# Attention over a context, then a routed expert layer: the ranking block of the first expert unit placed one block later, its weight halves made ahead, the last batch's value products in place, and TensorE's unit loop in two levels

## The chip, the cores and the metric

One core of one Trainium2 chip runs the kernel. The metric is the device time of one execution in microseconds. The kernel before took 1887.73 us (the median of 3 runs, 1886.63 to 1888.45).

## The reference, cut to what matters

```python
# x 16 x 100 x 512, ctx 16 x 722 x 512; 16 heads of 32; 8 experts of 512 -> 2048 -> 512, the best 2 for each row
x = x + tanh(g_xattn) * attention(layernorm(x), ctx, ctx)      # wq, wk, wv, wo with biases
n = layernorm(x)
logits = n @ Wr + br
thresh = top_k(logits, 2)[0][:, 1:2]
weights = softmax(where(logits >= thresh, logits, -inf))
h = gelu(einsum('td,edh->eth', n, W1) + b1)
x = x + tanh(g_ffn) * einsum('etd,te->td', einsum('eth,ehd->etd', h, W2) + b2, weights)
```

All is float32. The kernel makes most products as three products of fp32r halves: high by high, low by high and high by low.

## The kernel before, in words

**Attention phase.** A loop over 16 batches. A batch has four groups (g = 0 to 3) of four heads. For each group TensorE broadcasts the row maxima ("bc", line 473), computes the scores (line 490), multiplies values by probabilities (`weigh_values`, line 505), sums the probabilities (`sum_probs`, line 515) and, for the next group, computes scores for the maxima (`max_heads`, line 463). In a middle batch the stretches between these steps are filled with projections of the next batch (`project`). In the last batch, kind "last", there is no next batch, so these stretches are empty. VectorE subtracts the maxima (`shifted`, line 862) into `prob`, ScalarE takes exponentials (line 723), and GpSimd sums the tiles (lines 1160 to 1162). `shifted` of a group overwrites `prob`; so it waits on `pv_read`, which `weigh_values` of the group before raises. For g = 0 and 1 that product is issued by TensorE in the next group, behind `scores(0, 1)`; for g = 2 it is issued at the end of the group itself.

**Tail of a batch.** The previous batch's rows go through an output product (line 525), a residual (line 922), layernorm statistics (lines 929, 930), four small GpSimd instructions (`power2`, lines 1174 to 1179), `ln2_apply` on ScalarE (line 745), transposes (line 532), the gate product (line 539), `gate` (lines 936 to 939), `gate_weights` (944 to 947), `positions` on TensorE (lines 546, 547), `choices`, `choose`, `slots_of`, `keep_choices` (953 to 981) and a scatter to `expert_slots` in DRAM from GpSimd's queue (line 1207).

**Between the phases.** For the last batch this tail has no attention work beside it. The order of each engine is written out by hand there, and interleaves the tail with "unit 0", the first 256 rows of expert 0. A unit has NJ = 16 blocks of 128 hidden columns. A block j needs: `high` (ScalarE, line 1442: the fp32r high half of a 128 x 1024 weight tile), `low` (GpSimd, line 1465: the low half), `first` (TensorE, line 1405, twelve matmuls), `gelu` (ScalarE, 1434), `split_h` (VectorE, 1455 and 1459), `second` (TensorE, 1417 to 1419, six matmuls for 256 rows). Blocks 0 to 3 get their halves in the last batch (`first_high`, `first_low`, lines 1374 and 1379). There are RING = 8 buffers for the halves, HRING = 4 for h and PH = 3 PSUM banks for `ph`. `high(8)` overwrites block 0's buffer, so it waits for `second(0)`.

**The ranking block.** When the last batch has been counted, VectorE works out how many rows each expert has and cuts them into units (`sizes_of_units`, lines 1002 to 1016), TensorE sums (lines 664, 665), VectorE ranks (`pick_units`, 1024 to 1026), TensorE picks (line 671), and VectorE writes the `table` (line 1142) that raises `table_ready`. SyncE waits for it before it loads unit 1's rows; GpSimd waits for it in its expert part, loads half of b2 (line 1697), and only behind that makes `low(9)` onwards.

**Expert phase.** TensorE finishes unit 0's blocks, transposes unit 1's rows, and then goes through units in a loop, `over_units`: three nested levels of 2, 4 and 5 with a read of the table and a branch in each, and in the innermost a body for 2 or for 3 tiles of 128 rows (`by_size`). All engines use the same loop. Ten units of the table are active here.

Of the kernel before, what the change touches and what calls it, by code (L numbers as in the profile page):

```python
# [10 lines left out]
E, HID = 8, 2048  # L11
# [4 lines left out]
P = 128  # L16
# [124 lines left out]
def attention_phase(nc, A, sems):  # L141
# [6 lines left out]
    with ExitStack() as ctx:  # L148
# [246 lines left out]
        def tensor(pe):  # L395
# [162 lines left out]
            def iteration(b, kind, par):  # L558
                more, prev = kind != "last", kind != "first"
                for g in range(NG):  # L560
                    G = NG * b + g
                    unit = pe_units(pe, b + 1, g // 2) if more else None
                    base = UK * (g % 2)

                    def next_max(j):
                        if g < NG - 1:
                            max_heads(G + 1, par, g + 1, j)
                        elif more:
                            max_heads(G + 1, 1 - par, 0, j, nxt=b + 1)

                    def project(stretch):
                        if more:
                            for at in range(sum(SHARES[g][:stretch]), sum(SHARES[g][:stretch + 1])):
                                unit(base + at // DC, (at % DC,))

                    scores(G, g, par, (0, 1))
                    if g in (1, 2):
                        weigh_values(b, G - 1, par, g - 1)
                    elif g == 0 and prev:
                        weigh_values(b - 1, G - 1, 1 - par, NG - 1)  # L580
                    if g or prev:
                        sum_probs(G - 1)
                    project(0)
                    scores(G, g, par, (2,))
                    if g == 0 and more:
                        x_transposes(b, kind, b + 1)
                    if g == 1 and prev:
                        gate_transposes(b, kind, b - 1)
                    if g == 2 and prev:
                        positions(b, kind, b - 1)  # L590
                    project(1)
                    next_max(0)
                    if g == 0:
                        if prev:
                            out_product(b, kind, b - 1)
                        else:
                            bias_product(b, kind)
                    if g == 1 and more:
                        q_product(b, kind, b + 1)
                    if g == 2 and more:  # L600
                        q_transposes(b, kind, b + 1)
                    project(2)
                    next_max(1)
                    if g == 1 and prev:
                        gate_product(b, kind, b - 1)
                    project(3)
                    if g == 2:
                        weigh_values(b, G, par, g)
                        project(4)
                    if g < NG - 1 or more:  # L610
                        broadcast_shift(b, kind, f"bc{g}", G + 1)
# [46 lines left out]
            unit0.first(pe, 0, 4, FIRST)  # L658
            unit0.second(pe, 0, 2, FIRST // P)
            unit0.first(pe, 0, 5, FIRST)  # L660

            pe.wait_ge(units_step, N_ACTIVE)
            active = unit_active()
            pe.matmul(pt[0:NU, P // 2:P // 2 + 1], tri[0:NU, 0:NU], active, start=True, stop=True)
            pe.matmul(pt[0:1, P // 2 + 1:P // 2 + 2], ones[0:NU, 0:1], active, start=True, stop=True).then_inc(t_ready, 1)
            unit0.second(pe, 0, 3, FIRST // P)
            unit0.first(pe, 0, 6, FIRST)

            pe.wait_ge(units_step, N_PICK)
            for k, values in enumerate((unit_v[:, 0:1], unit_v[:, 1:2], units[:, C_EXP:C_EXP + 1])):  # L670
# [3 lines left out]
        def scalar(act):  # L674
# [158 lines left out]
            unit0 = A["unit0"]  # L833
            for c in range(DC):
                unit0.x_high(act, 0, c)
            unit0.gelu(act, 0, 0, 0)
            unit0.high(act, 0, 4)
            ln2_apply(B - 1)
            unit0.gelu(act, 0, 0, 1)
            gate_copy(B, "epi", B - 1)  # L840
            unit0.high(act, 0, 5)
            unit0.gelu(act, 0, 0, 2)
            unit0.high(act, 0, 6)
            gate_exps(B - 1)

        def vector(dve):
# [287 lines left out]
            choose(chosen)  # L1134
            slots_of(chosen, B - 1)
            keep_choices(B - 1)
            s = sizes_of_units()
            unit0.split_h(dve, 0, 3)
            pick_units(s)
            unit0.split_h(dve, 0, 4)  # L1140
            dve.wait_ge(t_ready, t_index(B, "epi", "pos") + 3)
            dve.tensor_copy(A["table"][:, 0:3 * (NU + 1)].rearrange("p (k n) -> p k n", k=3)[:, :, 0:NU],
                            pt[0:1, P:P + 3 * NU].rearrange("p (k n) -> p k n", k=3)).then_inc(table_ready, 1)
# [1 line left out]
        def gpsimd(pool):  # L1145
# [38 lines left out]
            def power2(b):  # L1184
                power(b, ln2_step, N_LN2 * (b + 1), rs2, off2, mv2, ln2_pow, ln2_done)
# [68 lines left out]
            iteration(B - 2, "mid", 0)  # L1254
            iteration(B - 1, "last", 1)
            unit0 = A["unit0"]
            power2(B - 1)
            store_rows(B - 1)
            unit0.low(pool, 0, 4)
            unit0.low(pool, 0, 5)  # L1260
            unit0.low(pool, 0, 6)
            scatter(B - 1)
            unit0.low(pool, 0, 7)
            unit0.low(pool, 0, 8)

            pool.wait_ge(tie_known, 1)
            return pool.value_load(A["table"][0:1, T_TIE:T_TIE + 1], min_val=0, max_val=1)
# [4 lines left out]
def expert_phase(nc, A, sems):  # L1272
# [5 lines left out]
    with ExitStack() as ctx:  # L1278
# [71 lines left out]
        def by_size(eng, n, size, body):  # L1350

            with eng.If(size < 3):
                body(n, 2)
            with eng.If(size > 2):
                body(n, 3)
# [169 lines left out]
        def tensor(pe):  # L1525
            def body(n, size):
                u, cols = n + 1, size * P
                for j in range(NJ):
                    first(pe, u, j, cols)
                    if j == 2:  # L1530
                        more = following(pe, n)
                    if j >= 2:
                        second(pe, u, j - 2, size)

                with pe.If(more > 0):
                    transposes(pe, u + 1, (0, 1), NS)
                second(pe, u, NJ - 2, size)
                with pe.If(more > 0):
                    transposes(pe, u + 1, (2, 3), NS)
                second(pe, u, NJ - 1, size)  # L1540

            second(pe, 0, 4, FIRST // P)
            for j in range(7, NJ):
                first(pe, 0, j, FIRST)
                second(pe, 0, j - 2, FIRST // P)
            transposes(pe, 1, (0, 1), NS)
            second(pe, 0, NJ - 2, FIRST // P)
            transposes(pe, 1, (2, 3), NS)
            second(pe, 0, NJ - 1, FIRST // P)
            over_units(pe, lambda n, size: by_size(pe, n, size, body))  # L1550

        def scalar(act):
            def weights(u, j):

                if j + AHEAD < NJ:
                    high(act, u, j + AHEAD)
                elif j % 2 == 0:
                    high(act, u + 1, j + AHEAD - NJ)
                    high(act, u + 1, j + AHEAD - NJ + 1)

            def body(n, size):
                u, e = n + 1, entry(act, T_EXPERT, n, E - 1)
                more = following(act, n)
                for j in range(NJ):
                    gelu(act, u, e, j)
                    if j + AHEAD < NJ:
                        weights(u, j)
                    elif j % 2 == 0:
                        with act.If(more > 0):
                            weights(u, j)  # L1570
                with act.If(more > 0):
                    for c in range(DC):
                        x_high(act, u + 1, c)

            for j in range(3, NJ):
                gelu(act, 0, 0, j)
                weights(0, j)
                if j == 9:
                    act.wait_ge(table_ready, 1)
                    act.wait_ge(dispatched, 1)  # L1580
                    act.dma_start(b2[:, 0:quarter], A["b2"][0:quarter].partition_broadcast(P)).then_inc(b2_in, 16)
                    act.dma_start(b2[:, quarter:2 * quarter], A["b2"][quarter:2 * quarter].partition_broadcast(P)).then_inc(b2_in, 16)
            for c in range(DC):
                x_high(act, 1, c)
            over_units(act, body)
            with act.Fori(0, B // PLACES) as i:
                for k in range(PLACES):
                    act.wait_ge(pair_done, PLACES * i + k + 1)
                    act.dma_start(A["out"][bass.ds(PLACES * i + k, 1)].rearrange("b l d -> (b l) d"), y1[k]).then_inc(o_out[k], 16)
            for k in range(PLACES):  # L1590
                act.wait_ge(o_out[k], 16 * (B // PLACES))

        def vector(dve):
# [19 lines left out]

            dve.wait_ge(table_ready, 1)
            dve.memset(py[:, NS - 1, :], 0.0)
            for j in range(5, NJ):
                split_h(dve, 0, j)
            for c in range(DC):
                x_low(dve, 1, c)
# [20 lines left out]
        def gpsimd(pool, tie):  # L1640
# [54 lines left out]
                by_size(pool, n, size, lambda n, k: store(row, k))  # L1695

            pool.dma_start(b2[:, 2 * quarter:E * D], A["b2"][2 * quarter:E * D].partition_broadcast(P)).then_inc(y_out, 16)
            for j in range(9, NJ):
                low(pool, 0, j)
            for j in range(AHEAD):  # L1700
                low(pool, 1, j)
# [158 lines left out]
```

## Time and profile before

| What | us |
|---|---|
| Median of 3 runs | 1887.73 |
| Lowest and highest | 1886.63, 1888.45 |
| The profiled execution, its own time | 1885.03 |
| Its span, first to last instruction | 1883.5 |
| TensorE busy in it | 1745.4 (93%) |
| VectorE, ScalarE, GpSimd busy | 984.9, 842.9, 1060.9 |
| Mean granted TensorE clock, full speed being 1 | 0.962 |

Positions on the time axis count from the first instruction of the span. The last batch's group 0 begins near 1072, the last attention instruction ends near 1133, unit 0 runs from 1135 to 1207, the ten units of the loop from 1212 to 1834, and the gathers and sums that write the output from there to the end. In rows of the timeline, square brackets hold the idle time of the engine ahead of the row and what ended it.

### The profile page before, as it was taken

Reading aid. Unit: us, or ns where it says so; the run is one execution under the profiler, and the core shown is the slowest. Engines: PE = TensorE matmul, PEld = TensorE weight load, DVE = VectorE, ACT = ScalarE, POOL = GpSimd, SP = SyncE. Lnnn points to the kernel's source line nnn. Section 1 sums busy time; section 2 is a strip of 40 time slices with the busy share of each in tenths; the row PEclk is TensorE's granted clock in tenths of the full one; section 3 lists DMA queues with packets and bytes.
Section 4 is the critical chain, followed back from the end, with each engine's and each line's share of the span. In section 5 each row is a group of like instructions: output and inputs, shape, how many; then the busy total and the mean of one; then the engine's idle time right before and its main releaser. Section 6 shows DMA issues by size and latency. Waiting matters only on the chain.

```text
span 1883.5 us, 37415 instructions
## 1 busy us (share of the span) xinstructions
PE 1745.4 (93%) x13578; PEld 1429.9 (76%) x13579; DVE 984.9 (52%) x2158; ACT 842.9 (45%) x1477; POOL 1060.9 (56%) x787
## 2 busy tenths in 40 slices
PE   8999999999999999999999867899999999999990
PEld 7677777777767777777776645799999889998880
DVE  3566576666666657657666665323323342433424
ACT  4454554554544545454455434433333443534420
POOL 2355555464555555546556355655555575756864
PEclk9999999999999999999999967999999999999995
DMA  6223123123122222312312313544344454544545
GB/s 211 77 62 96 46 70 100 41 70 105 36 84 91 66 75 71 96 46 70 97 45 70 108 28 119 208 151 158 123 164 145 138 202 145 206 157 149 192 127 173
DMA packets 103283, 208.01 MB, mean 110 GB/s; under 512 B 11368, under 2 KB 62248, under 8 KB 102508
## 3 DMA queue, kind: packets, MB, share of 16 engines
q1 hardware_dynamic: 90220, 173.53, 28.2%
q0 software_dynamic: 10880, 28.34, 4.8%
q10 hardware_dynamic: 2048, 4.33, 0.7%
q8 instruction: 87, 1.43, 0.3%
q14 instruction: 48, 0.39, 0.1%
HBM read 148.60 MB, written 57.54 MB: 109 GB/s over the span
## 4 chain that ended last, share of the span: by engine, by line
PE 77%; DVE 9%; issue 6%; ACT 4%; DMA 2%; POOL 1%; SPq 1%; POOLq 0%; DVEq 0%; ACTq 0%
PE ph L1405 17%; PE py L1418 6%; PE py L1419 6%; PE py L1417 6%; PE psc L490 4%; PE po L505 4%; PE pa L380 4%; PE pa L388 3%; PE pt L525 3%; PE pa L381 3%; PE pa L382 3%; PE pa L390 3%; PE pa L389 3%; PE pt L438 2%; PE pm L490 2%
## 5 line engine op out<-in xcount | busy, mean ns | idle before, releaser
L1465 POOL TENSOR_TENSOR wl<-wraw,wh 128x1024 fp32r<-128x1024 f32 x172 | 408.8, 2397 | 153.2 <-ACT wh L1442 139.8
L723 ACT ACTIVATE prob<-prob,mkey 122x400 f32<-122x400 f32 x384 | 218.0, 620 | 202.5 <-DVE prob L862 202.2
L1455 DVE CAST hh<-ph 128x384 fp32r<-128x384 f32 (+1 forms) x176 | 96.0, 546 | 396.9 <-ACT ph L1434 396.4
L1160 POOL TENSOR_TENSOR acc<-prob 122x800 f32<-122x800 f32 x64 | 121.6, 1900 | 309.6 <-ACT prob L723 309.6
L1434 ACT ACTIVATE ph<-ph,b 128x384 f32<-128x384 f32 (+1 forms) x176 | 96.0, 545 | 370.9 <-PE ph L1405 370.9
L1405 PE MATMUL ph<-xh,wh 128*128 128x384 f32 (+1 forms) x704 | 225.9, 321 | 7.8 <-issue 7.8
L1405 PE MATMUL ph<-xh,wl 128*128 128x384 f32 (+1 forms) x704 | 225.1, 320 | 0.0
L1405 PE MATMUL ph<-xl,wh 128*128 128x384 f32 (+1 forms) x704 | 224.6, 319 | 0.0
L862 DVE TENSOR_TENSOR prob<-psc,shift 122x400 f32<-122x400 f32 x256 | 134.6, 567 | 149.3 <-PE po L505 143.8
L380 PE MATMUL pa<-ch,wkh 128*128 128x366 f32 x512 | 189.7, 371 | 12.1 <-DVE kl L872 7.7
L880 DVE CUSTOM_DVE_ANT_0 junk<-pm,mrow 100x732 bf16<-100x732 f32 x128 | 117.9, 921 | 151.2 <-PE psc L463 116.2
L1417 PE MATMUL py<-wh,hh 128*128 128x512 f32 x464 | 184.7, 398 | 0.5 <-DVE hl L1459 0.5
L1418 PE MATMUL py<-wl,hh 128*128 128x512 f32 x464 | 183.8, 396 | 0.0
L1419 PE MATMUL py<-wh,hl 128*128 128x512 f32 x464 | 183.7, 396 | 0.0
L1442 ACT ACTIVATE wh<-wraw 128x1024 fp32r<-128x1024 f32 x172 | 178.5, 1049 | 0.0
L381 PE MATMUL pa<-cl,wkh 128*128 128x366 f32 x512 | 169.9, 332 | 0.0
L382 PE MATMUL pa<-ch,wkl 128*128 128x366 f32 x512 | 169.0, 330 | 0.0
L734 ACT ACTIVATE diag<-ident,mx 100x100 fp32r<-100x100 f32 x256 | 93.5, 376 | 164.5 <-DVE mx L880 163.0
L388 PE MATMUL pa<-wvh,ch 128*122 128x512 f32 x384 | 161.7, 421 | 0.3 <-ACT vv L699 0.3
L390 PE MATMUL pa<-wvl,ch 128*122 128x512 f32 x384 | 151.4, 394 | 0.0
L389 PE MATMUL pa<-wvh,cl 128*122 128x512 f32 x384 | 151.1, 393 | 0.0
L1405 PEld LDWEIGHTS ph<-xh,wh 128*128 128x128 f32 x704 | 134.9, 192 | 17.0 <-issue 9.7
(195 smaller groups left out, 3934.6 us busy)
## 6 DMA issues: line engine op xcount, KB each, us to landing
wraw<-in_W SPq DMA_DIRECT2D x176, 512.0 KB, 4.5
expert_slots<-zero SPq DMA_DIRECT2D x32, 1024.0 KB, 9.4
craw<-in_ctx SPq DMA_DIRECT2D x16, 732.0 KB, 6.3
craw<-in_ctx SPq DMA_DIRECT2D x16, 712.0 KB, 5.4
xr<-expert_slots SPq DMA_DIRECT2D x10, 768.0 KB
expert_slots<-y POOLq DMA_DIRECT2D x7, 768.0 KB, 4.0
xn<-in_x SPq DMA_DIRECT2D x16, 200.0 KB
x<-in_x SPq DMA_DIRECT2D x16, 200.0 KB
```

The costliest lines, as they stand in the source:

```text
L380: pe.matmul(o, wh, ch[half][:, c, :], start=(c == 0), stop=False)
L381: pe.matmul(o, wh, cl[half][:, c, :], start=False, stop=False)
L382: last = pe.matmul(o, wl, ch[half][:, c, :], start=False, stop=(c == DC - 1))
L388: pe.matmul(o, xh, wvh[:, c, :], start=(c == 0), stop=False)
L389: pe.matmul(o, xl, wvh[:, c, :], start=False, stop=False)
L390: last = pe.matmul(o, xh, wvl[:, c, :], start=False, stop=(c == DC - 1))
L723: act.activation(prob[0:KT, t, :], prob[0:KT, t, :], ACT.Exp, bias=mkey[:, bass.ds(NT * b + t, 1)], scale=SCALE).then_inc(p_ready, 1)
L1405: last = pe.matmul(ph[j % PH][:, 0:cols], w, x[:, c, 0:cols], start=(k == 0), stop=(k == 3 * DC - 1))
L1417: pe.matmul(py[:, k, :], h_h, wh[j % RING][:, 1, :], start=a, stop=False)
L1418: pe.matmul(py[:, k, :], h_h, wl[j % RING][:, 1, :], start=False, stop=False)
L1419: last = pe.matmul(py[:, k, :], h_l, wh[j % RING][:, 1, :], start=False, stop=b)
L1465: pool.tensor_tensor(wl[j % RING][:, :, :], wraw[(j // 2) % RAW][:, :, j % 2, :], f32(wh[j % RING][:, :, :]), ALU.subtract).then_inc(e_lo, 1)
```

## The change

It has five parts. (1) In the last batch, `weigh_values` of groups 0 and 1 is issued at the end of the group itself. (2) ScalarE makes `high` of blocks 4 to 7 in one go ahead of the first gelu; GpSimd makes `low` of blocks 4 to 6 ahead of `power2`, and that of 7 between the store of rows and the scatter; `low(8)` moves behind `table_ready`. (3) TensorE's sums, VectorE's `sizes_of_units`, `pick_units` and TensorE's picks each come one block later in unit 0. (4) Behind a gelu of unit 0 ScalarE makes the half of block j + 5 in place of j + 4. (5) TensorE's unit loop has two levels, 8 by 5; other engines keep three.

```diff
@@ tensor, iteration
-                    if g in (1, 2):
+                    if g in (1, 2) and more:
                         weigh_values(b, G - 1, par, g - 1)
...
+                    if g == 2 or g < 2 and not more:
+                        weigh_values(b, G, par, g)
                     if g == 2:
-                        weigh_values(b, G, par, g)
                         project(4)
@@ tensor, between the phases
             unit0.first(pe, 0, 5, FIRST)
+            unit0.second(pe, 0, 3, FIRST // P)
+            unit0.first(pe, 0, 6, FIRST)
             pe.wait_ge(units_step, N_ACTIVE)
...
-            unit0.second(pe, 0, 3, FIRST // P)
-            unit0.first(pe, 0, 6, FIRST)
+            unit0.second(pe, 0, 4, FIRST // P)
+            unit0.first(pe, 0, 7, FIRST)
             pe.wait_ge(units_step, N_PICK)
@@ scalar, between the phases
+            for j in range(AHEAD, RING):
+                unit0.high(act, 0, j)
             unit0.gelu(act, 0, 0, 0)
-            unit0.high(act, 0, 4)
             ln2_apply(B - 1)
             unit0.gelu(act, 0, 0, 1)
             gate_copy(B, "epi", B - 1)
-            unit0.high(act, 0, 5)
             unit0.gelu(act, 0, 0, 2)
-            unit0.high(act, 0, 6)
             gate_exps(B - 1)
@@ vector, between the phases
             keep_choices(B - 1)
+            unit0.split_h(dve, 0, 3)
             s = sizes_of_units()
-            unit0.split_h(dve, 0, 3)
+            unit0.split_h(dve, 0, 4)
             pick_units(s)
-            unit0.split_h(dve, 0, 4)
+            unit0.split_h(dve, 0, 5)
@@ gpsimd, between the phases
+            for j in range(AHEAD, RING - 1):
+                unit0.low(pool, 0, j)
             power2(B - 1)
             store_rows(B - 1)
-            unit0.low(pool, 0, 4)
-            unit0.low(pool, 0, 5)
-            unit0.low(pool, 0, 6)
+            unit0.low(pool, 0, RING - 1)
             scatter(B - 1)
-            unit0.low(pool, 0, 7)
-            unit0.low(pool, 0, 8)
@@ expert phase, tensor
-            second(pe, 0, 4, FIRST // P)
-            for j in range(7, NJ):
+            second(pe, 0, 5, FIRST // P)
+            for j in range(8, NJ):
...
-            over_units(pe, lambda n, size: by_size(pe, n, size, body))
+            with pe.Fori(0, E) as i:
+                with pe.If(entry(pe, T_SIZE, i * ROUNDS, NS) > 0):
+                    with pe.Fori(0, ROUNDS) as k:
+                        n = i * ROUNDS + k
+                        size = entry(pe, T_SIZE, n, NS)
+                        with pe.If(size > 0):
+                            by_size(pe, n, size, body)
@@ expert phase, scalar
                 gelu(act, 0, 0, j)
-                weights(0, j)
+                if j + 5 < NJ:
+                    high(act, 0, j + 5)
+                elif j >= NJ - AHEAD:
+                    weights(0, j)
@@ expert phase, vector
-            for j in range(5, NJ):
+            for j in range(6, NJ):
                 split_h(dve, 0, j)
@@ expert phase, gpsimd
-            for j in range(9, NJ):
+            for j in range(RING, NJ):
                 low(pool, 0, j)
```

## Rows read from the trace of the kernel before

**Rows 1.** Page: busy time (us, share, instructions), and the chain that ended last.

```profile
PE 1745.4 (93%) x13578; PEld 1429.9 (76%) x13579; DVE 984.9 (52%) x2158; ACT 842.9 (45%) x1477; POOL 1060.9 (56%) x787
...
PE 77%; DVE 9%; issue 6%; ACT 4%; DMA 2%; POOL 1%; SPq 1%; POOLq 0%; DVEq 0%; ACTq 0%
```

**Rows 2.** Windows: stretch, length, busy (count) of PE, PEld, DVE, ACT, POOL; PE clock; DMA share, GB/s.

```profile
1112.60:1143.30 30.70, 19.12 (x171) 12.37 (x172) 17.29 (x47) 12.15 (x22) 17.61 (x11) 0.50 0.29 99
...
1150.10:1156.90 6.80, 6.80 (x30) 6.22 (x29) 3.75 (x5) 3.83 (x5) 6.78 (x4) 0.51 0.30 75
...
1167.20:1174.10 6.90, 3.66 (x13) 2.96 (x14) 4.75 (x8) 0.00 (x0) 2.66 (x2) 0.51 0.45 152
```

**Rows 3.** Timeline of PE in the last batch: start us, us, engine, line, operation.

```profile
1090.24 0.45 PE L473 MATMUL pt<-diag,onesr 100*128 100x400 f32 x1 [3.09 <-ACT diag L734]
...
1092.08 2.20 PE L505 MATMUL po<-prob,vv 122*32 122x100 f32 x48
...
1102.24 1.50 PE L539 MATMUL pt<-wr,x2t 128*100 128x8 f32 x8
1104.73 0.70 PE L473 MATMUL pt<-diag,onesr 100*128 100x400 f32 x1 [0.99 <-ACT diag L734]
```

**Rows 4.** Timeline of DVE in the last batch.

```profile
1094.38 1.06 DVE L862 TENSOR_TENSOR prob<-psc,shift 122x400 f32<-122x400 f32 x2 [3.67 <-PE po L505]
...
1109.99 1.06 DVE L862 TENSOR_TENSOR prob<-psc,shift 122x400 f32<-122x400 f32 x2 [4.88 <-PE po L505]
```

**Rows 5.** Timeline of DVE between the phases.

```profile
1145.45 0.69 DVE L929 BATCH_NORM_STATS2 st<-x 100x6 f32<-100x512 f32 x1
...
1153.83 3.59 DVE L939 TENSOR_SCALAR sel<-lg,m 100x8 f32<-100x8 f32 x1
...
1162.20 0.15 DVE L1002 TENSOR_REDUCE prob<-seen 40x1 f32<-40x8 f32 x1
...
1164.72 5.16 DVE L1016 TENSOR_TENSOR unit_v<-prob 40x1 f32<-40x1 f32 x1
```

**Rows 6.** Line 939 in the whole trace: count, shortest, median and longest in ns.

```profile
L939 DVE TENSOR_SCALAR sel<-lg,m x16: 219/222/3590, 154.7 to 1153.8; 100x8 f32<-100x8 f32 x16
```

**Rows 7.** Timeline of POOL between the phases.

```profile
1138.57 1.27 POOL L1191 TENSOR_TENSOR x<-x,gbo 100x512 f32<-100x512 f32 x1
1146.80 0.26 POOL L1174 TENSOR_SCALAR off<-mv 100x1 f32<-100x1 f32 x1 [6.96 <-DVE mv L930]
...
1150.35 7.04 POOL L1465 TENSOR_TENSOR wl<-wraw,wh 128x1024 fp32r<-128x1024 f32 x3
...
1165.18 4.68 POOL L1465 TENSOR_TENSOR wl<-wraw,wh 128x1024 fp32r<-128x1024 f32 x2
1177.25 0.63 POOL L1697 DMA_DIRECT2D b<-in_b  x1 [7.39 <-issue]
1177.89 21.27 POOL L1465 TENSOR_TENSOR wl<-wraw,wh 128x1024 fp32r<-128x1024 f32 x9
```

**Rows 8.** Timeline of PE in unit 0 and at the loop's entry.

```profile
1157.80 0.32 PE L547 MATMUL pt<-sel,ones 100*100 100x8 f32 x2
...
1169.94 0.29 PE L664 MATMUL pt<-prob,tri 40*40 40x1 f32 x2 [6.08 <-DVE unit_v L1016]
...
1175.47 0.23 PE L671 MATMUL pt<-prob,units 40*1 40x40 f32 x2
1175.63 0.50 PE L1417 MATMUL py<-wh,hh 128*128 128x512 f32 x1
...
1178.56 0.40 PE L1417 MATMUL py<-wh,hh 128*128 128x512 f32 x1
...
1212.52 0.68 PE L1405 MATMUL ph<-xh,wh 128*128 128x384 f32 x1 [5.77 <-issue]
```

**Rows 9.** Timeline of PE at the sixth unit of the loop.

```profile
1536.53 0.43 PE L1405 MATMUL ph<-xh,wh 128*128 128x384 f32 x1 [1.54 <-issue]
```

**Rows 10.** DMA queue that brings instructions, from 1206 to 1213 us: packets, MB, share.

```profile
q8 instruction: 1, 0.02, 0.9%
```

## The prediction

> **What bounds the kernel now.** The page comes first: TensorE is busy for 93% of the span and carries 77% of the chain that ended last [rows 1]. Its matmuls can't be made fewer by this change, so the gain must come from places where TensorE stands still or runs at half clock. The ten units of the loop leave no such place but one. The change touches the stretch from 1072 to 1213 us, where the last batch and its tail have too little work beside them.
>
> I read that stretch by windows, for the clock. TensorE is granted 1.2 GHz (0.50) from 1112.6 to 1143.3, and again in shorter stretches behind gaps [rows 2]. Then the timelines, engine by engine. Three waits stand out. VectorE's `shifted` waits 3.67 and 4.88 us for `weigh_values` [rows 4]. TensorE waits 6.08 us for `sizes_of_units` [rows 8]. At the loop's entry TensorE is idle for 5.77 us that nothing in the profile releases [rows 8].
>
> **Part 1, values in place.** Group 1 first. `weigh_values` of group 0 moves ahead of the broadcast at 1090.24, into 3.09 us of idle time [rows 3]; it takes at most 2.2 us there, so it costs nothing. Behind the broadcast nothing then holds `shifted` but the first scores, which end near 1091.3, so it starts at 1091.35 in place of 1094.38 [rows 4]: 3.0 us sooner. What is late next is GpSimd, which lays out the next queries at 1095.3 behind a `low`, 2.35 us long; `max_heads`, now at 1095.4, only just meets it. Group 2: the gate product now ends at 1103.74 - 3.0 = 1100.7, the 2.2 us product follows it [rows 3], and the broadcast goes out at 1102.9, where without the product it would be 1104.73 - 3.0 = 1101.7. Its scores let `shifted` start 2.0 us later, at 1104.95 in place of 1109.99 [rows 4]. So the batch ends **5.0 us** sooner. Bounds: 3.0 (group 2 gives back all it gains) and 3.67 + 4.88 = 8.5 (all waiting goes). I take 5.0, since the broadcast's delay is read from the rows.
>
> **Part 2, the halves.** The rows show why VectorE was late. `sel` on 100 x 8 elements takes 0.22 us in the median of 16 and 3.59 us here [rows 6]; it ends at 1157.42, with GpSimd's streak of three `low` (1150.35 + 7.04) [rows 5, 7]. L1016 on 40 elements takes 5.16 us and ends at 1169.88, with the next streak (1165.18 + 4.68) [rows 5, 7]. Both streaks leave these places. The Trainium skill, "SBUF — State Buffer", section "Who interferes with whom", states the rule: a VectorE instruction with two SBUF inputs, or in a two-port mode, fully blocks while GpSimd holds the shared ports. By that rule the trace agrees, at 3.59 us against 0.22.
>
> The three `low` now start when the residual bias ends, at 1139.84, and end at 1139.84 + 7.04 = 1146.9 [rows 7]. `power2` started at 1146.80 [rows 7], so it moves by 0.1 to 0.2 us: nothing. Beside the streak lie line 922 and the 0.69 us of statistics [rows 5], which never met a busy GpSimd in 16 batches, so their cost is open: from 0 to 1.4 us, if they too wait for 1146.9. I take 0, since VectorE's other instructions with one SBUF input (line 862) keep their time beside a busy GpSimd. ScalarE's four `high` fill some 4 us in which it waits for the first gelu's input. `low(7)` ends at 1152.7, a microsecond ahead of `sel`. SyncE's two last pairs of weights go out sooner, and nobody waits for them.
>
> **Part 3, the ranking.** On the old time axis: `positions` ends at 1158.1 whatever happens on VectorE, since TensorE reaches it only then [rows 8]. `choices` to `keep_choices` take 2.8 us, to 1161.1; `split_h(3)` goes to 1162.0; `sizes_of_units`, 2.7 us without its blocked end [rows 5], to 1164.7. TensorE ends `first(5)` at 1169.94 - 6.08 = 1163.9 [rows 8], the next matmul could start 0.2 sooner (they overlap), and `second` and `first` together take 1178.56 - 1175.63 = 2.9 us [rows 8]. So `second(3)` and `first(6)` go to 1166.6: no wait, the 6.08 us are gone. `second(4)`, `first(7)` and the picks end at 1170.1, in place of 1175.7 [rows 8]. `second(5)` is 1.4 more, to 1171.5. Then a **new wait**: `first(8)` needs `low(8)`, which now stands behind `table_ready` and the load of b2. From the picks to the end of that `low` it takes 1177.89 - 1175.6 + 2.35 = 4.6 us [rows 7, 8], so 1174.8; TensorE waits 3.3 us. Before, `first(8)` started one `second` behind 1178.56, at 1179.96 [rows 8]. So **5.2 us**; bounded by 1.9 (twice that wait) and 8.5 (none). After it `low` at 2.35 us a block stays ahead of TensorE's 2.82.
>
> **Clock.** The gap of 6.08 us was followed by 1.2 GHz to 1174.1, of which TensorE worked 3.3 us, so it lost 1.6 [rows 2, 8]. The new gap can bring 6.8 us of 1.2 GHz, all of it with work, as the one at 1150.1 did [rows 2]: 3.4 lost. So **+1.8**. Bounds: one such dip less elsewhere, -3.4, or one more, +3.4.
>
> **Part 5, the loop.** TensorE's entry passes three levels and shows 5.77 us idle [rows 8]; the step to the sixth unit passes two and shows 1.54 [rows 9]. One level is thus worth at most the 4.23 between, which holds also what only an entry has; a third of 5.77 is 1.9. I take **1.9**, bounded by 0 and 4.2. In that gap one 16 KB piece of instructions arrives [rows 10]. The Trainium skill, "Runtime: NRT & Kernel Launch", section "Instruction fetch mechanics", says that a taken branch out of the pages held forces a fetch before going on; by that the body's fetch stays and the level would give near 0. Part 4 keeps `high` ahead of `low`, at no cost.
>
> **Sum.** -5.0 - 5.2 + 1.8 - 1.9 = -10.3. The profiled execution's own 1885.03 would become 1874.7. The median of the runs is 2.7 above it, and I forecast from the median: 1887.73 - 10.3 = **1877.4 us**. Everything behind (units at 100% TensorE, then the gathers) only shifts, since no weight load is waited for there.
>
> **Rivals.**
> - *No new wait*: GpSimd comes to `low(8)` in time, the clock holds. For it: the b2 load takes only 0.63 us [rows 7]. Against: the order puts it behind the table. Time: 1877.4 - 3.3 - 3.4 = 1870.7. Chance 0.12.
> - *The port moves the stall*: the statistics block behind the three `low` (+1.4), and TensorE, idle longer ahead of the transposes, gets a further dip (+3.4): 1882.2. For it: two instructions on VectorE did block. Chance 0.15.
> - *The entry is a fetch*: no gain from the loop, perhaps another piece on the way: 1879.3 to 1881. For it: rows 10. Against: the sixth unit's gap comes without any entry to new code. Chance 0.13.
> - *Slower*: the new loop exposes each unit's step, at TensorE's sequencer. Eight boundaries show no gap now, and one shows 1.54 [rows 9]; the loop's price would show in each. Beyond (10.3 + 3.8) / 8 = 1.8 us a boundary the kernel is slower by over 0.2%. At 2.0 each: 1893. Against: the innermost level is the same as before, with one index term less. Chance 0.05.
> - The forecast's own case, 0.55.
>
> **How the numbers follow.** 0.2% is 3.8 us, about what a measurement here can tell. Faster by more means below 1884.0: the forecast, the first rival, most of the second and third, 0.86. Within 0.2%: their upper ends, 0.09. Slower: 0.05. The range goes from the first rival's 1871 to 1883.5, which takes in the second's and the third's; what lies beyond is a dip more or less and the slower case, 2 in 10.
>
> **What would show each step.** Right: `shifted` in groups 1 and 2 without a wait on po; `sel` near 0.22 us and L1016 near 0.15; no wait at L664; a wait of about 3 us at `first(8)` with GpSimd's `low(8)` just ended; an entry gap near 3.9 us. Wrong: a BATCH_NORM_STATS2 above 0.69; L664 still waiting; an entry gap of 5 or more; gaps between units.

## The result, and the profile after

The changed kernel took 1873.92 us (median of 5 runs, 1872.19 to 1878.86) against 1886.63 (5 runs): ratio 0.9936, 95% interval 0.9920 to 0.9952, or 12 us less by that ratio. Measured again later in six runs on one chip, the ratio was 0.9945 (0.9923 to 0.9967), or 10.4 us, with a median of 1877.21. The forecast was 10.3 us less, to 1877.4.

The page of the profiled execution (1872.19 us, span 1870.7 in place of 1883.5): busy us, share and instructions by engine, and the granted clock in 40 slices.

```profile
PE 1741.5 (93%) x13578; PEld 1427.4 (76%) x13579; DVE 976.7 (52%) x2158; ACT 842.4 (45%) x1477; POOL 1059.9 (57%) x787
...
PEclk9999999999999999999999968899999999999995
```

TensorE is as busy as before [rows 1]. So I read the timelines of the same stretch, TensorE's first. Lines of the code have moved by up to ten.

```profile
1093.11 0.45 PE L473 MATMUL pt<-diag,onesr 100*128 100x400 f32 x1 [1.92 <-ACT diag L737]
...
1103.79 2.23 PE L505 MATMUL po<-prob,vv 122*32 122x100 f32 x48
1105.95 0.70 PE L473 MATMUL pt<-diag,onesr 100*128 100x400 f32 x1
...
1147.60 0.56 PE L532 MATMUL pt<-ident,xn 100*128 100x100 f32 x4 [3.27 <-ACT xn L748]
...
1153.10 0.32 PE L547 MATMUL pt<-sel,ones 100*100 100x8 f32 x2
...
1161.90 0.23 PE L667 MATMUL pt<-prob,tri 40*40 40x1 f32 x2
...
1165.33 0.23 PE L674 MATMUL pt<-prob,units 40*1 40x40 f32 x2
...
1170.14 0.58 PE L1406 MATMUL ph<-xh,wh 128*128 128x256 f32 x1 [3.00 <-POOL wl L1466]
...
1204.04 0.68 PE L1406 MATMUL ph<-xh,wh 128*128 128x384 f32 x1 [5.57 <-issue]
...
1526.87 0.44 PE L1406 MATMUL ph<-xh,wh 128*128 128x384 f32 x1 [1.47 <-issue]
```

The row at 1161.90 has no wait, where 6.08 us stood [rows 8]. A wait of 3.00 us for GpSimd's half now stands at 1170.14. The last two rows are the loop's entry and its sixth unit: their gaps are nearly those of before [rows 8, 9].

VectorE: `shifted` in groups 1 and 2 of the last batch, the statistics, `sel`, and the end of `sizes_of_units`.

```profile
1094.50 1.06 DVE L864 TENSOR_TENSOR prob<-psc,shift 122x400 f32<-122x400 f32 x2 [0.92 <-PE psc L490]
...
1108.27 1.06 DVE L864 TENSOR_TENSOR prob<-psc,shift 122x400 f32<-122x400 f32 x2 [3.04 <-PE psc L490]
...
1142.29 0.69 DVE L931 BATCH_NORM_STATS2 st<-x 100x6 f32<-100x512 f32 x1
...
1150.99 0.22 DVE L941 TENSOR_SCALAR sel<-lg,m 100x8 f32<-100x8 f32 x1
...
1159.69 0.14 DVE L1018 TENSOR_TENSOR unit_v<-prob 40x1 f32<-40x1 f32 x1
```

It now waits for the scores (psc), no longer for the value product (po) [rows 4]; 3.59 and 5.16 us [rows 5] have become 0.22 and 0.14. GpSimd:

```profile
1138.06 7.06 POOL L1466 TENSOR_TENSOR wl<-wraw,wh 128x1024 fp32r<-128x1024 f32 x3
1145.21 0.26 POOL L1177 TENSOR_SCALAR off<-mv 100x1 f32<-100x1 f32 x1
...
1167.10 0.62 POOL L1707 DMA_DIRECT2D b<-in_b  x1 [7.76 <-issue]
1167.73 23.53 POOL L1466 TENSOR_TENSOR wl<-wraw,wh 128x1024 fp32r<-128x1024 f32 x10
```

The streak of three ends at 1145.12, and `power2` starts behind it without idle time, although the statistics' last instruction ended at 1143.32.

**A ledger by intervals.** Absolute positions mislead here. The last batch's first broadcast is at 1075.45, against 1072.43, though nothing before it was changed. So I measure between events that both traces have:

| Interval on TensorE | Before | After | Difference | After, second trace |
|---|---|---|---|---|
| Start to the last batch's first broadcast | 1072.43 | 1075.45 | +3.0 | 1075.86 |
| To its last broadcast | 47.90 | 43.37 | -4.5 | 45.03 |
| To its last value product | 11.08 | 10.87 | -0.2 | 11.08 |
| To `positions` (second matmul) | 26.39 | 23.41 | -3.0 | 23.41 |
| To `first(8)` | 22.16 | 17.04 | -5.1 | 17.05 |
| To the end of unit 0 | 26.79 | 28.33 | +1.5 | 28.26 |
| Gap at the loop's entry | 5.77 | 5.57 | -0.2 | 5.51 |
| Loop to the last store of y | 626.39 | 625.10 | -1.3 | 625.14 |
| Gathers and output | 44.59 | 41.56 | -3.0 | 47.03 |

The sum is -12.8, the difference of the spans. The last column is the same changed kernel, profiled again (`e11_changed_again` below; span 1878.4). The later traces tell which of these differences stay. The first to the last broadcast took 41.4 to 45.0 us in the twelve traces with the values in place (mean 43.6), against 47.90 and 47.70 in the two without. `positions` to `first(8)` took 17.04 to 17.08 in all eight that have the new wait, and from there to the end of unit 0 it was 28.3 to 29.5. The gathers took 40.9 to 47.0 us in the thirteen traces other than that of the kernel before, although their code is the same in all: the -3.0 there is spread, and not the change. The other intervals are looked at below.

### The profile page after: what moved, and what is told of

The parts are those of the page before. It is cut to its first block, busy times and chain, and to the rows that moved or that the text cites. A ratio compares the mean times of both kernels' runs of the same rounds, so it can differ in the third digit from the quotient of the medians.

```text
span 1870.7 us, 37428 instructions
## 1 busy us (share of the span) xinstructions
PE 1741.5 (93%) x13578; PEld 1427.4 (76%) x13579; DVE 976.7 (52%) x2158; ACT 842.4 (45%) x1477; POOL 1059.9 (57%) x787
## 4 chain that ended last, share of the span: by engine, by line
PE 77%; DVE 8%; issue 6%; ACT 4%; DMA 2%; POOL 2%; SPq 1%; DVEq 0%; POOLq 0%; ACTq 0%
PE ph L1406 18%; PE py L1419 6%; PE py L1420 6%; PE py L1418 6%; PE psc L490 4%; PE pa L380 4%; PE po L505 4%; PE pa L388 3%; PE pa L381 3%; PE pa L382 3%; PE pt L525 3%; PE pa L390 3%; PE pa L389 3%; PE pt L438 2%; PE pm L490 2%
## 5 line engine op out<-in xcount | busy, mean ns | idle before, releaser
L1406 PE MATMUL ph<-xh,wh 128*128 128x384 f32 (+1 forms) x704 | 225.8, 321 | 10.4 <-issue 7.5
```

The costliest lines, as they stand in the source:

```text
L1406: last = pe.matmul(ph[j % PH][:, 0:cols], w, x[:, c, 0:cols], start=(k == 0), stop=(k == 3 * DC - 1))
```

## The experiments

Each is timed against the kernel before on the same chip; a difference in us below is what its ratio makes of the median of before, and intervals come from its trace. A diff is against the changed kernel where nothing else is said. Parts alone first.

**Three loop levels again** (part 5 undone).

```diff
-            with pe.Fori(0, E) as i:
-                with pe.If(entry(pe, T_SIZE, i * ROUNDS, NS) > 0):
...
+            over_units(pe, lambda n, size: by_size(pe, n, size, body))
```

> The changed kernel with TensorE's unit loop back in three levels. Theory A (a level costs nearly nothing; the entry gap went only from 5.77 to 5.57 us and the sixth unit's from 1.54 to 1.47): gaps of 5.6 to 5.8 and 1.5, time within 1 us of the changed kernel apart from the spread, so some 12 us under the kernel before. Rival B (the prediction's: a level is worth 1.9 us): gap 7.5, time 1.9 us above the changed kernel.

Ratio 0.9969 (0.9954 to 0.9983), median 1879.13 of 9 runs; its own profiled execution took 1872.56. Entry gap:

```profile
1203.70 0.68 PE L1406 MATMUL ph<-xh,wh 128*128 128x384 f32 x1 [5.78 <-issue]
```

The gap at the sixth unit is 1.55. By these traces a level is worth 0.2 us at the entry and 0.1 at the sixth unit; by the medians it would be 5. That had to be measured side by side:

> The changed kernel itself, to be read beside the others of this call. 11 to 13 us below the kernel before.

> The changed kernel with three levels again, beside the changed kernel on the same chip. Theory A (the level costs 0.3 us, and the first measurement's 5 us between the two was spread): within 1.5 us of the changed kernel. Rival B (a level costs more than its gaps show): 3 to 5 us above it.

The same two kernels on the same chip, six runs each: 0.9945 (0.9923 to 0.9967) with two levels, 0.9947 (0.9927 to 0.9967) with three. So the 5 us was spread (and the changed kernel's 10.4 us fell a little short of the 11 to 13 that I expected). In this second pair the entry gap is 5.51 us with two levels and 5.45 with three, so even the 0.2 us was spread; the sixth unit's is 1.47 and 1.55 again. Part 5 is worth nothing that can be measured. Runs of one kernel spread over 10 us or more here (1871.78 to 1884.89 for the changed one), so an interval in a trace tells more than a median of few.

**Values in place alone** (part 1; the diff is against the kernel before).

```diff
-                    if g in (1, 2):
+                    if g in (1, 2) and more:
...
+                    if g == 2 or g < 2 and not more:
+                        weigh_values(b, G, par, g)
                     if g == 2:
-                        weigh_values(b, G, par, g)
```

> The kernel before with only the last batch's value products in place. Theory A (the part is worth 4.6 us by itself, read from the two traces): the last product of the last batch starts 4.6 us sooner against its own batch start, and the whole time falls by 4 to 6 us. Rival B (TensorE's clock gives part of it back: denser work shifts which stretches run at 1.2 GHz): the trace shows the 4.6, but the time falls by 1 to 3 or by 7 to 8.

Ratio 0.9965 (0.9950 to 0.9980): 6.6 us less, above Theory A's 4 to 6 and below the rival's 7, with an interval that takes in both. First to last broadcast 43.37 us, the changed kernel's own figure. What is left of the old order shows where it bites, in the rows of TensorE and then of VectorE:

```profile
1153.85 0.34 PE L546 MATMUL pt<-sel,tri 100*100 100x8 f32 x2 [2.76 <-DVE sel L940]
1166.31 0.29 PE L665 MATMUL pt<-prob,tri 40*40 40x1 f32 x2 [4.70 <-DVE unit_v L1017]
```

```profile
1148.95 4.85 DVE L940 TENSOR_SCALAR sel<-lg,m 100x8 f32<-100x8 f32 x1
...
1161.10 5.16 DVE L1017 TENSOR_TENSOR unit_v<-prob 40x1 f32<-40x1 f32 x1
```

In the kernel before, TensorE came to `positions` late, at half clock, just when the blocked `sel` ended, and didn't wait [rows 2, 8]. Here it came at full clock, and waited 2.76 us. The blocked `sel` and the slow clock hid each other.

**Ranking and halves alone** (parts 2 to 4, without 1 and 5).

```diff
-                    if g in (1, 2) and more:
+                    if g in (1, 2):
...
-                    if g == 2 or g < 2 and not more:
-                        weigh_values(b, G, par, g)
                     if g == 2:
+                        weigh_values(b, G, par, g)
...
-            with pe.Fori(0, E) as i:
...
+            over_units(pe, lambda n, size: by_size(pe, n, size, body))
```

> The kernel before with the moved low and high halves and the ranking one block later, without the values in place and with three loop levels. Theory A: the wait for the unit sizes (6.08 us) is gone, a wait of 3.0 us on the low half of block 8 takes its place; 5 to 9 us below the kernel before, depending on one stretch at 1.2 GHz. Rival B (the two parts only pay together, since both remove the same idle time): under 3 us.

Ratio 0.9978 (0.9963 to 0.9992): 4.2 us less, a little under Theory A's 5 to 9, above the rival's 3. The broadcasts are 47.70 us apart as before; the new wait is there to the hundredth, and the entry gap, at 6.99 us, is the longest seen:

```profile
1179.51 0.58 PE L1405 MATMUL ph<-xh,wh 128*128 128x256 f32 x1 [3.00 <-POOL wl L1465]
...
1216.03 0.68 PE L1405 MATMUL ph<-xh,wh 128*128 128x384 f32 x1 [6.99 <-issue]
```

6.6 + 4.2 = 10.8, between the two measurements of the whole, 10.4 and 12.1: the parts add up within the intervals.

**The new wait taken away.** `low(8)` goes ahead of the table, behind VectorE's unit sizes:

```diff
             scatter(B - 1)
+            pool.wait_ge(units_step, N_ACTIVE)
+            unit0.low(pool, 0, RING)
...
-            for j in range(RING, NJ):
+            for j in range(RING + 1, NJ):
```

> The changed kernel with the low half of block 8 ahead of the table, behind a wait of GpSimd for the end of the unit sizes. Theory A: GpSimd makes it from about 1160 to 1162.4 in idle time, VectorE's ranking is not touched, the 3.0 us wait of TensorE at block 8 is gone and with it the stretch at 1.2 GHz behind it (1.7 us): 3 to 5 us below the changed kernel. Rival B (the unit 1 rows or the next halves become what ends the wait): the wait moves, under 1 us.

Ratio 0.9925 (0.9900 to 0.9950). The wait went from 3.00 to 0.26:

```profile
1175.92 0.39 PE L1408 MATMUL ph<-xh,wh 128*128 128x256 f32 x1 [0.26 <-POOL wl L1468]
```

From the picks to the end of unit 0 it takes 29.00 us, where the changed kernel took 33.14: 4.1 less, which is 2.7 of the wait and 1.4 of the stretch at 1.2 GHz behind it, absent here. The next run has the same `low` without the guard (the diff is against the one just shown):

```diff
             scatter(B - 1)
-            pool.wait_ge(units_step, N_ACTIVE)
             unit0.low(pool, 0, RING)
```

> The same low half directly behind the scatter, without that wait. Theory A (VectorE with two SBUF inputs waits for a busy GpSimd): it starts near 1159.3, L1018 (40 elements, 0.14 us now) ends only with it near 1161.7, TensorE's sum comes late by 0 to 0.3 us, so the time is that of the guarded one within 1 us, but L1018 takes about 2 us. Rival B (the ranking is not held up): L1018 stays at 0.14 us.

Ratio 0.9932 (0.9911 to 0.9952). VectorE was blocked, but at another instruction than I had named, line 1014 with 40 x 13 elements and two inputs in SBUF; first its row, then GpSimd's:

```profile
1161.47 3.11 DVE L1014 SCALAR_TENSOR_TENSOR prob<-units,prob 40x13 f32<-40x13 f32 x1
```

```profile
1162.08 2.46 POOL L1467 TENSOR_TENSOR wl<-wraw,wh 128x1024 fp32r<-128x1024 f32 x1
```

It takes 0.23 us elsewhere in the same trace, and here it ends with the `low`, although the trace shows it starting 0.6 us ahead of that. From `positions` to the picks it is 13.73 us against the guarded 12.25 and the changed kernel's 12.23, so the guard is worth 1.5 us of this interval (the whole times, 0.9925 and 0.9932, don't tell the two apart): why the changed kernel keeps GpSimd idle there, and what that idleness need not cost.

**`power2` sooner.**

```diff
-            for j in range(AHEAD, RING - 1):
+            for j in range(AHEAD, RING - 2):
                 unit0.low(pool, 0, j)
             power2(B - 1)
             store_rows(B - 1)
+            unit0.low(pool, 0, RING - 2)
             unit0.low(pool, 0, RING - 1)
```

> The changed kernel with the low half of block 6 behind the store of rows in place of ahead of power2. Theory A: power2 starts 0.3 us behind the statistics, 1.6 us sooner; the two halves behind the store then end near 1152, and the selection (0.22 us now) blocks until they end if it starts before: net gain 0 to 1.6 us. Rival B (the block costs more than is gained): 0 to 2 us slower than the changed kernel, with L941 at 1 to 2 us.

Ratio 0.9919 (0.9891 to 0.9947) from 4 runs. `power2` starts 0.3 us behind the statistics, but two `low` now reach into `sel`:

```profile
1152.83 2.54 DVE L941 TENSOR_SCALAR sel<-lg,m 100x8 f32<-100x8 f32 x1
```

TensorE waits 0.46 us for it. From the last value product to `positions`: 22.66 against 23.41, a net gain of 0.75 us of the 1.6.

**The loop's gaps.** First the order of the two bodies, then the number of levels.

```diff
-                            by_size(pe, n, size, body)
+                            with pe.If(size > 2):
+                                body(n, 3)
+                            with pe.If(size < 3):
+                                body(n, 2)
```

> The changed kernel with the body for three tiles written ahead of the one for two, in TensorE's loop. Rival B (the 5.57 us at the loop's entry is mostly the fetch of code behind a far branch; the first unit has three tiles): the gap falls by 1 to 3 us. Theory A (it is the sequencer's reads and branches): the gap stays between 5.3 and 5.8 us.

One execution, 1873.84 us. All but 0.65 us of the gap at the entry is gone, more than either theory allowed, and another has come, at the second unit:

```profile
1198.59 0.44 PE L1406 MATMUL ph<-xh,wh 128*128 128x384 f32 x1 [0.65 <-issue]
...
1272.22 0.68 PE L1406 MATMUL ph<-xh,wh 128*128 128x384 f32 x1 [5.18 <-issue]
```

The first unit has three tiles. With the body for two written first, TensorE has to jump over it at the entry; with the body for three first, it jumps over the other one at the end of the first unit. Each order pays some 5 us, once, at the first jump across a body that has not run. Of the queue that brings instructions, the stretch from 1266 to 1273 us of this kernel shows

```profile
q8 instruction: 3, 0.05, 3.7%
```

and the same stretch of the changed kernel no piece at all; there one piece arrives in the entry's gap, at 1201.2, and the next as it ends, at 1204.3. The Trainium skill, "Runtime: NRT & Kernel Launch", section "Instruction fetch mechanics", says that a taken branch out of the pages held forces a fetch. The traces agree with that rule; it gives no price, and here it is about 5 us.

```diff
-            with pe.Fori(0, E) as i:
-                with pe.If(entry(pe, T_SIZE, i * ROUNDS, NS) > 0):
-                    with pe.Fori(0, ROUNDS) as k:
...
+            with pe.Fori(0, NU) as n:
+                size = entry(pe, T_SIZE, n, NS)
+                with pe.If(size > 0):
+                    by_size(pe, n, size, body)
```

> The changed kernel with a single level in TensorE's loop, 40 turns with one table read and branch each. Theory A (levels cost TensorE time only at the sixth unit): the 1.47 us gap there goes, the entry gap falls by 0.2 to 1 us. Rival B (each level costs 1.9 us at the entry): the entry gap falls to 3.7 us.

Ratio 0.9940 (0.9919 to 0.9961). Entry and sixth unit:

```profile
1207.11 0.68 PE L1406 MATMUL ph<-xh,wh 128*128 128x384 f32 x1 [4.93 <-issue]
...
1528.93 0.43 PE L1406 MATMUL ph<-xh,wh 128*128 128x384 f32 x1 [0.23 <-issue]
```

The second level costs 1.2 us at the sixth unit, and some 0.6 at the entry, where the other kernels with two levels have 5.48 to 5.80. The third level, which the change removed, starts anew only at entry 20, which ten units never reach.

**Together.** The guarded `low(8)` with `power2` sooner, and the same with one level and the larger body first (the diffs are those above).

> The changed kernel with the guarded low half of block 8 and power2 sooner, together. Theory A: from the last batch's last product to the positions 0.7 us less than the changed kernel, from the picks to the end of unit 0 29.0 us in place of 33.1; 4 to 5 us below the changed kernel run beside it. Rival B (the clock's stretches swamp it): under 2 us, with the two intervals of the trace as said.

Ratio 0.9920 (0.9902 to 0.9938), beside 0.9945 of the changed kernel: 4.7 us, with intervals that overlap. The picks' interval is 29.01 us; the one to `positions` 22.93, 0.5 less than the changed kernel's, not 0.7.

> That kernel with one loop level on TensorE and the body for three tiles written first. Theory A (entry gap is a far branch's fetch, the sixth unit's is the second level): gaps of 0.2 to 0.7 us at the entry, 4.5 to 5.2 at the second unit, 0.2 or none at the sixth, 2 us less than the changed kernel's 7.3 in all, and 6 to 8 us below the changed kernel run beside it. Rival B: the fetch gap appears at the entry again.

Ratio 0.9912 (0.9896 to 0.9927), median 1870.62 against 1877.21 of the changed kernel: 6.2 us by the ratios. One loop gap is left:

```profile
1268.60 0.68 PE L1409 MATMUL ph<-xh,wh 128*128 128x384 f32 x1 [5.01 <-issue]
```

This kernel's median lies below those of the kernel before and the changed one, though its interval and that of the changed kernel run beside it still overlap, between 0.9923 and 0.9927.

## Why the prediction was right, and where it was not

The time, the direction and the main mechanism held: two waits went, and one came. That the sum came out to a few tenths of the later measurement is luck, as two of its terms were wrong. Point by point:

- **Part 1**, forecast 5.0, measured 4.5 in this trace and 4.2 as a mean of twelve (from 2.9 to 6.5). The step short by some tenths is the start of `shifted` in group 2: 2.3 us behind its broadcast (1105.95 to 1108.27), not 2.05, since the scores ran at 1.2 GHz. `max_heads` met the laid-out queries with 0.5 us to wait.
- **Part 2**, the port: right. `sel` 0.22, L1018 0.14. The open cost of the statistics was 0, as taken: 0.69 us at 1142.29, beside a streak from 1138.06 to 1145.12. The Trainium skill, "SBUF — State Buffer", section "Who interferes with whom", says that an instruction with one SBUF input and no two-port mode does not contend; the trace agrees. `power2` came where the sum had it, 15.52 us behind the last value product in place of 15.39. But I had left the statistics where they were, and they ended 1.5 us sooner against that product, because the output product ran in 5.08 us, not 6.0. So `power2` waited 1.6 us for a streak that began no sooner, and this gain was lost. I had left 0.1 us of room under a chain that the clock can shorten by one.
- **Part 3**: -5.1 against 5.2 forecast, the new wait 3.00 against 3.3.
- The **clock** term, +1.8, was wrong in its working. It took 1.6 us off the 3.4, for the slow stretch behind the old gap. But the 5.2 of part 3 already holds that gain: it sets matmuls at full clock against the old positions, which include the slow stretch. So the term had to be +3.4, and the whole sum -8.7, or 1879.0. The interval behind the new wait shows +1.5, close to the 1.8 by luck: the stretch at 1.2 GHz was 3.4 us long, not 6.8, and TensorE worked through it:

```profile
1170.00:1173.40 3.40, 3.26 (x14) 3.16 (x15) 0.00 (x0) 0.29 (x1) 3.40 (x3) 0.50 1.01 416
```

- **Part 5** is the step that failed: I took 1.9 us for one level, a third of the entry's gap. It showed 0.3 in two gaps of one pair of traces and 0.0 in the other pair, and nothing measurable in the time. The gap is one far jump's fetch and not three equal levels; body order moved all of it but 0.65 us. That was my third rival, given 0.13: it was true in its mechanism, and its time of 1879.3 to 1881 was not what came. The gain that part 5 lacked was made up by luck, by things that I did not forecast.
- **What made it up.** The -3.0 before `positions` is the slow stretch of [rows 2] at 1150.1, absent after:

```profile
1146.40:1153.20 6.80, 5.61 (x46) 5.37 (x46) 3.04 (x13) 4.99 (x8) 3.91 (x5) 1.00 0.45 127
```

  That is not secured by the change. The kernel with the guard has the changed kernel's code up to there, and 26.50 us in place of 23.41 in that interval, with the slow stretch back:

```profile
1151.60:1158.40 6.80, 6.80 (x29) 6.22 (x29) 2.19 (x11) 3.32 (x4) 2.12 (x1) 0.50 0.57 182
```

  The kernel with one level, too, took 27.7. The +3.0 ahead of the last batch is the clock's as well: there TensorE was granted 1.2 GHz for 23.9 us before and for 30.7 after, and for 30.7 or 34.1 in the twelve other traces, whose last batch began at 1074.7 to 1077.4. So is the -1.3 in the loop (3.5 us at 1.2 GHz behind the entry, not 5.9). In the gathers, one took 3.67 us to issue before and none over 1.7 after; but in the changed kernel's second trace one took 5.00, and the gathers 47.03 us in all, more than before. So of the 12.8 us between the two spans, +3.0 - 3.0 - 1.3 - 3.0 = -4.3 is not securely the change's.
- **The terms alone**: -4.5 - 5.1 + 1.5 - 0.3 = -8.4, of which the traces repeat all but the 0.2 at the entry. The measured 10.4 and 12.1 are 2 to 4 more. The interval of the 10.4 (6 to 15 us) takes in 8.4, that of the 12.1 (9 to 15) does not. Part of the rest may be a slow stretch that the new order makes rarer; of eleven traces with parts 1 to 4 eight had that interval at 22.7 to 23.4 us and three at 25.0 to 27.7, against 26.4 in the kernel before and 26.5 in the one with the ranking alone. That is too few to call it shown.

## What to carry to other kernels

When GpSimd works beside VectorE, look in the trace for a tiny VectorE instruction whose end is the end of GpSimd's streak; then move the streak to where VectorE's instructions read at most one input from SBUF, and check what the moved work now holds up on GpSimd itself. A guard, one wait of GpSimd on VectorE's count, did better in the trace than a place far away: 3 us of waiting went, and the ranking kept its pace. A gap at a loop's entry is not evidence on the number of its levels; exchange the bodies to see whether it is a jump across code not yet fetched. With runs spread over 10 us, judge parts by intervals between events that both traces have, and by more than one trace of each kernel where it can be had.

## What had not been expected of the hardware

- A blocked VectorE instruction doesn't get in between GpSimd's back-to-back ones: with the values alone, `sel` took 4.85 us, where one `low` lasts 2.35.
- Two instructions of the same kind can differ in this: line 938 on 100 x 1 took 0.15 us at 1153.76 in the kernel before, beside a busy GpSimd; line 939 on 100 x 8, right behind it, took 3.59. One element is not enough to go free, as L1016 on 40 x 1 with two inputs in SBUF took 5.16.
- The far jump cost 4.9 to 7.0 us in different kernels: 6.74 and 6.99 in the two kernels with some of the parts alone, 5.45 to 5.80 in most others. I have not tested why.
- The same code between the same two events, from the last value product to `positions`, took 23.4 to 27.7 us in different traces, by where stretches at 1.2 GHz fell.
